# Position bias moved into the first experts' stage, transposed router logits, results summed from PSUM, equal score pieces

## The diff under test

Four edits. (1) `stage_distance` is dissolved: its loads come first in moe0; the first norm runs on VectorE ahead of the logits, its transposes and products on TensorE during routing, the second norm, SiLU and transposes are dealt out over the 39 turns of the expert loop, and the last product comes right after the loop. (2) The logits are made with experts on partitions (4 groups of 512 tokens), get their bias on ScalarE, and are turned back by 16 small products. (3) After the loop VectorE makes the leaky part itself and adds shared outputs straight from PSUM, with four banks in turn. (4) Score rows over 512 keys are cut in equal halves.

```diff
@@ moe0, TensorE @@
-            for t in range(NT):
-                out = m.O[0][:, t * E:(t + 1) * E]
-                for c in range(DC):
-                    nc.tensor.matmul(out, m.XT[:, c, t * P:(t + 1) * P], wt[:, c, :], start=(c == 0), stop=False)
-                last = nc.tensor.matmul(out, gb[:, t // QB, :], wg[:, :], start=False, stop=True)
+            for n in range(NG):
+                for c in range(DC):
+                    last = nc.tensor.matmul(m.SH[n][0:E, :], wt[:, c, :], m.XT[:, c, n * GRP:(n + 1) * GRP],
+                                            start=(c == 0), stop=(c == DC - 1))
+                last.then_inc(lined, 1)
+            for t in range(NT):
+                pe.wait_ge(lined_sb, t // 4 + 1)
+                last = nc.tensor.matmul(m.O[0][:, t * E:(t + 1) * E], logits_t[:, t * P:(t + 1) * P], m.ident[0:E, 0:E],
+                                        start=True, stop=True)
...
+            pe.wait_ge(dist_loaded, 128)
+            for t in range(QB):
+                pe.wait_ge(smooth0, t + 1)
...
+                    last = nc.tensor.transpose(spare[t % 2][:, c * P:(c + 1) * P], far_b.h[:, t, c * P:(c + 1) * P], m.ident[:, :])
...
+                    last = nc.tensor.matmul(spare[t % 2][:, 0:D], far_b.ht[:, c, t * P:(t + 1) * P], w1[:, c, :],
...
@@ turn_rows(s) of the loop, TensorE @@
+                if TURN_AT <= s < TURN_AT + QB:
+                    t = s - TURN_AT
+                    pe.wait_ge(smooth1, t + 1)
+                    for c in range(DC):
...
+                        last = nc.tensor.transpose(m.T[s % 2][:, at:at + P], far_b.h[:, t, c * P:(c + 1) * P], m.ident[:, :])
@@ moe0, ScalarE @@
             turn_scalar(nc, act_, m, m.XT, turned, freed)
+            norm_scalar(nc, act_, kn[0], stats0, rooted0, QB)
+            act_.wait_ge(biased, 1)
+            nc.scalar.copy(bias[:, 0:B], m.O[1][0:E, 0:B]).then_inc(biased_sb, 1)
...
+                nc.scalar.activation(logits_t[:, n * GRP:(n + 1) * GRP], m.SH[n][0:E, :], ACT.Identity,
+                                     bias=bias[:, 2 * n // NG:2 * n // NG + 1]).then_inc(lined_sb, 1)
...
+            for t in range(QB):
+                act_.wait_ge(normed0, t + 1)
+                nc.scalar.activation(far_b.h[:, t, :], far_b.h[:, t, :], ACT.Silu).then_inc(smooth0, 1)
...
@@ the loop, ScalarE @@
+                    nc.scalar.copy(far_b.ht[:, :, t * P:(t + 1) * P], m.T[s % 2][:, D:2 * D]
+                                   .rearrange("p (c n) -> p c n", c=DC)).then_inc(dist_copied1, 1)
...
-            for n in range(1, NG):
-                leak_shared(n)
-                if n >= 2:
-                    keep_shared(n - 1)
-            keep_shared(NG - 1)
+                if s == ROOT_AT:
+                    norm_scalar(nc, act_, kn[1], stats1, rooted1, QB)
+                if NORM_AT <= s < NORM_AT + QB:
+                    t = s - NORM_AT
+                    act_.wait_ge(normed1, t + 1)
+                    nc.scalar.activation(far_b.h[:, t, :], far_b.h[:, t, :], ACT.Silu).then_inc(smooth1, 1)
@@ after the loop, VectorE @@
-                    dve.wait_ge(all_out, t + 1)
                     dve.wait_ge(back_in[t // 2], 32 * K)
-                    for c in range(K):
...
+                    if n == 0:
+                        dve.wait_ge(all_out, t + 1)
+                        shared = shared_out[:, t, :]
+                    else:
+                        dve.wait_ge(all_down, t + 1)
+                        shared = m.TO[t % 4][:, 0:D]
+                    nc.vector.scalar_tensor_tensor(m.Y[:, t, :], back[:, t, 0, :], k.w2[:, t, 0:1], shared,
+                                                   ALU.mult, ALU.add).then_inc(summed_up, 1)
...
@@ cond1 @@
-    if cosine:
-        stage_distance(nc, m, d, loads)
     stage_project_norm(nc, m, name + "_in", w.front, m.X, tokens_in, m.XT, g_in, (g_loaded, 16), loop_at + 4096,
-                       also=None if cosine else loads)
+                       also=loads)
@@ attention loops, TensorE @@
-                    for lo in range(0, L, 512):
-                        hi = min(lo + 512, L)
+                    off = row_offset(L)                  # 0 if L <= 512 else 512 - L // 2
+                    cuts = (0, L) if L <= 512 else (0, L // 2, L)
+                    for lo, hi in zip(cuts, cuts[1:]):
+                        out = m.S[k % 2][:, off + lo:off + hi]
```

More of the change, by code:

```diff
@@ L126 @@
 NORM_BYTES = 640
[L129 to L158, removed]
 def stage_setup(nc, m, d):
@@ L202, in stage_moe0 @@
     g = m.sb("moe0_g", [64, B], F32, r + 96)
-    gb = m.sb("moe0_gb", [64, B, P], F32, r + 128)
-    r += 128 + B * P * 4
+    bias = m.sb("moe0_logit_bias", [E, 8], F32, r + 128)
+    r += 160
     k = Parts()
@@ L239, in stage_moe0 @@
     where_row = m.sb("moe0_where_row", [P, NK, P], BF16, r)
+    logits_t = m.sb("moe0_logits_t", [E, B * S], F32, r)
     r += NK * P * 2
@@ L258, in stage_moe0 @@
     leak_all = [m.sb(f"moe0_shared_leak{i}", [P, GRP], F32, r + 12288 + 2048 * i) for i in range(2)]
-    r += 8 * 2048
+    shared_out = m.sb("moe0_shared_out", [P, 4, D], F32, r + 16384)
+    r += 8 * 2048 + 4096
     back = m.sb("moe0_back", [P, NT, K, D], F32, r)
     r += NK * 1024
-    small, weights, shared_weights, turned, freed, g_wide, logits, steps, exped, made = (m.sem("moe0_" + s) for s in (
-        "small_loaded", "weights_loaded", "shared_loaded", "turned", "freed", "g_wide", "logits", "steps", "exped", "made"))
+    small, weights, shared_weights, turned, freed, biased, biased_sb, lined, lined_sb, logits, steps, exped, made = (m.sem("moe0_" + s) for s in (
+        "small_loaded", "weights_loaded", "shared_loaded", "turned", "freed", "biased", "biased_sb", "logit_rows", "logit_rows_sb", "logits", "steps", "exped", "made"))
     hots, ranked, spotted, sorted_, owned, listed, placed = (m.sem("moe0_" + s) for s in (
@@ L273, in stage_moe0 @@
     back_in = [m.sem(f"moe0_back_in{i}") for i in range(NT // 2)]
+    far_b = Parts()
+    far_b.h = m.sb("dist_h", [P, QB, D], F32, r)
+    far_b.ht = m.sb("dist_ht", [P, DC, S], F32, r + 8192)
+    r += 16384
+    w0, b0, g0, b1, g1 = (m.sb(f"dist_row{i}", [P, D], F32, r + i * 1024) for i in range(5))
+    r += 5 * 1024
+    w1 = m.sb("dist_w1", [P, DC, D], F32, r)
+    w2 = m.sb("dist_w2", [P, DC, HEADS], F32, r + 2048)
+    b2 = m.sb("dist_b2", [HEADS, 8], F32, r + 2176)
+    far = m.sb("dist_pos", [P, QB], F32, r + 2208)
+    far_b.out = m.sb("dist_out", [HEADS, S + P], F32, r + 2240)
+    r += 2240 + (S + P) * 4
+    kn = [norm_buffers(m, r + i * NORM_BYTES, f"dist_n{i}") for i in range(2)]
+    (dist_loaded, dist_made, posed, stats0, rooted0, normed0, smooth0, dist_turned0, dist_copied0, mixed, mixed_sb, shifted, stats1,
+     rooted1, normed1, smooth1, dist_turned1, dist_copied1, headed, headed_sb, dist_stored) = (m.sem("dist_" + s) for s in (
+         "loaded", "made", "posed", "stats0", "rooted0", "normed0", "smooth0", "turned0", "copied0", "mixed", "mixed_sb", "shifted",
+         "stats1", "rooted1", "normed1", "smooth1", "turned1", "copied1", "headed", "headed_sb", "stored"))
+    SHIFT_AT, STATS_AT, ROOT_AT, NORM_AT, TURN_AT = 1, 4, 13, 15, 20
+    spare = (m.T[1], m.O[0])
     CONSTANTS = 7
@@ L284, in _ @@
             sp.dma_start(g[:, :], d["cond_t"]).then_inc(small, 16)
+            row = lambda v: v.rearrange("(a n) -> a n", a=1).broadcast_to([P, D])
+            for dst, src in ((w0, d["L1_cond_w0"].rearrange("a n -> (a n)")), (b0, d["L1_cond_b0"]), (g0, d["L1_cond_g0"]),
+                             (b1, d["L1_cond_b1"]), (g1, d["L1_cond_g1"])):
+                sp.dma_start(dst[:, :], row(src)).then_inc(dist_loaded, 16)
+            sp.dma_start(w1[:, :, :], d["L1_cond_w1"].rearrange("(c p) n -> p c n", p=P)).then_inc(dist_loaded, 16)
+            sp.dma_start(w2[:, :, :], d["L1_cond_w2"].rearrange("(c p) n -> p c n", p=P)).then_inc(dist_loaded, 16)
+            sp.dma_start(b2[:, 0:1], d["L1_cond_b2"].rearrange("(n a) -> n a", a=1)).then_inc(dist_loaded, 16)
             for e in (E, E + 1) + tuple(range(E)):
@@ L294, in _ @@
                 sp.wait_ge(stored[i], 16 * len(range(i, TS, STORES)))
+            sp.wait_ge(headed_sb, 2)
+            sp.dma_start(d["distance"], far_b.out[:, :]).then_inc(dist_stored, 16)
+            sp.wait_ge(dist_stored, 16)
         @block.gpsimd
         def _(pool):
+            nc.gpsimd.iota(far[:, :], pattern=[[P, QB]], base=0, channel_multiplier=1,
+                           allow_small_or_imprecise_dtypes=True).then_inc(dist_made, 1)
+            nc.gpsimd.memset(far_b.out[:, 0:P], FAR).then_inc(dist_made, 1)
             nc.gpsimd.iota(number[:, :], pattern=[[1, P]], base=0, channel_multiplier=0,
@@ L350, in shared_down @@
                     q = 4 * n + t
-                    if q >= 2:
-                        pe.wait_ge(all_out, q - 1)
+                    if n == 0:
+                        if q >= 2:
+                            pe.wait_ge(all_out, q - 1)
```

(121 more changed lines are left out.)

100 lines of the change are left out of this document (12 added, 88 removed).

## What the kernel has to compute

```python
# first mixture of experts (E=8, top 2 of 8, plus 2 shared experts that every token uses)
logits = (x @ wt.T + repeat(g @ wg.T)) / 2            # g: one row for each batch
scores = softmax(logits); topk_w, topk_idx = top_k(scores, 2); topk_w /= topk_w.sum()
y = sum over the 2 chosen e of topk_w * ((leaky(x @ w_gate[e]) * (x @ w_up[e])) @ w_down[e])
y = y + (leaky(x @ sw_gate) * (x @ sw_up)) @ sw_down

# bias by distance, made from weights alone, used by layer 1's attention with 16 heads (cond1)
h = silu(ln(pos @ w0 + b0, g0)); h = silu(ln(h @ w1 + b1, g1)); h = h @ w2 + b2

# scores of a causal row of 128 queries against L = 128 ... 1024 keys, in three attention stages
sim = q @ k.T + bias; attn = softmax(sim)
```

## Where the time went without the edit

| | |
|---|---|
| median of 3 runs | 3309.34 us (3306.02 to 3314.08) |
| profiled execution: its own time, its span | 3299.75 us, 3298.0 us |
| granted TensorE clock, mean | 0.94 of full |
| PE busy | 2958.7 us (90%) |
| DVE (VectorE) busy | 1885.2 us (57%) |
| ACT (ScalarE) busy | 1581.1 us (48%) |
| POOL (GpSimd) busy | 359.9 us (11%) |

### Profiler output for the unedited kernel

How to read it: one execution, slowest core, us unless ns; L and a number is a source line. 1 busy time by engine, 2 the same in 40 slices (tenths; PEclk the granted TensorE clock), 3 DMA queues, 4 the chain that set the end, 5 groups by cost and what they waited for, 6 DMA issues and landing times. The chain is left out here.

```text
span 3298.0 us, 50153 instructions
## 1 busy us (share of the span) xinstructions
PE 2958.7 (90%) x17227; PEld 2078.5 (63%) x17227; DVE 1885.2 (57%) x4565; ACT 1581.1 (48%) x3848; POOL 359.9 (11%) x681
## 2 busy tenths in 40 slices
PE   6887999899999998846799999997999999959996
PEld 5645666556777777424477777764477777736674
DVE  3355555346777766857577777445577777432223
ACT  1412555435666661734466666333466666213332
POOL 1550000001111100000000000000011111012222
PEclk7987999999999999877899999998999999979998
DMA  3455442154444420012622222003644443341112
GB/s 98 131 137 79 53 54 28 54 162 161 130 147 141 127 85 26 0 31 65 190 73 78 70 66 71 23 2 109 213 142 139 132 152 106 116 152 34 33 34 91
DMA packets 242483, 308.25 MB, mean 93 GB/s; under 512 B 27261, under 2 KB 185085, under 8 KB 242096
## 3 DMA queue, kind: packets, MB, share of 16 engines
q1 hardware_dynamic: 235082, 285.50, 30.3%
q0 software_dynamic: 7152, 19.54, 2.1%
HBM read 231.31 MB, written 73.21 MB: 92 GB/s over the span
## 5 line engine op out<-in xcount | busy, mean ns | idle before, releaser
L2289 ACT ACTIVATE cond_p<-cond_p,cond_negm 128x128 f32<-128x128 f32 (+7 forms) x768 | 593.0, 775 | 415.0 <-DVE cond_negm L2320 414.3
L2270 PE MATMUL ps_o<-cond_pt,cond_v 128*64 128x256 f32 (+1 forms) x3840 | 478.1, 370 | 4.9
L2248 PE MATMUL ps_s<-cond_k_high,cond_q_high 128*128 128x512 f32 (+3 forms) x1152 | 441.0, 389 | 16.3 <-DVE cond_negm L2320 8.2
L2320 DVE CUSTOM_DVE_ANT_0 cond_p<-ps_s,cond_side,cond_null_scores 128x128 f32<-128x128 f32 (+7 forms) x512 | 403.9, 811 | 29.8 <-PE ps_s L2250 23.9
L2250 PE MATMUL ps_s<-cond_k_both,cond_q_both 128*128 128x512 f32 (+3 forms) x1152 | 388.9, 350 | 0.0
L2260 PE MATMUL ps_t<-ident,cond_p 128*128 128x128 f32 x2304 | 348.7, 281 | 6.8 <-ACT cond_pt L2294 4.8
L2270 PEld LDWEIGHTS ps_o<-cond_pt,cond_v 128*64 128x64 f32 x3840 | 237.3, 136 | 167.7 <-issue 69.7
L2260 PEld LDWEIGHTS ps_t<-ident,cond_p 128*128 128x128 f32 x2304 | 249.8, 140 | 105.8 <-issue 77.4
L1392 ACT ACTIVATE attn_pt<-ps_t 128x512 f32<-128x512 f32 (+3 forms) x384 | 172.7, 490 | 251.1 <-PE ps_t L1353 196.5
L2248 PEld LDWEIGHTS ps_s<-cond_k_high,cond_q_high 128*128 128x128 f32 x1152 | 221.0, 192 | 48.8 <-DVE cond_negm L2320 20.9
L2328 DVE COPY cond_pt<-ps_t 128x512 f32<-128x512 f32 (+1 forms) x240 | 140.4, 585 | 167.6 <-PE ps_t L2260 165.9
(11 more groups left out here) (476 smaller groups left out, 4704.8 us busy)
## 6 DMA issues: line engine op xcount, KB each, us to landing
mqa_q_halves<-cond_q_cut SPq DMA_DIRECT2D x96, 512.0 KB, 4.7
cond_q_both<-mqa_q_halves SPq DMA_DIRECT2D x384, 128.0 KB, 3.2
cond_q_high<-mqa_q_halves SPq DMA_DIRECT2D x192, 128.0 KB, 3.0
cond_side<-in_fside_16xSxS SPq DMA_DIRECT2D x32, 512.0 KB, 6.9
moe_experts<-in_L_ffn_W SPq DMA_DIRECT2D x16, 1024.0 KB, 12.4
cond_side<-in_fside_16xSxS SPq DMA_DIRECT2D x32, 448.0 KB, 5.6
cond_side<-in_fside_16xSxS SPq DMA_DIRECT2D x32, 384.0 KB, 5.1
cond_side<-in_fside_16xSxS SPq DMA_DIRECT2D x32, 320.0 KB, 4.6
```

What stands on the lines that cost most here:

```text
L2248: nc.tensor.matmul(m.S[k % 2][:, lo:hi], c32(a.Q1[i][:, h, s * P:(s + 1) * P]), c32(a.K1[:, keys]), start=True, stop=False)
L2270: last = nc.tensor.matmul(sums[u % ON][h * HD:(h + 1) * HD, s0 * P:2 * P], a.V[:, b * QB + kb, :], PT[c % PT_SLOTS][:, (2 * h + s0) * P:(h ...
L2289: nc.scalar.activation(p, p, ACT.Exp, bias=negm[u % SMALL][:, r:r + 1], scale=-1.0, accum_out=rsum[u % SMALL][:, r:r + 1]).then_inc(exped, 1)
L2320: nc.vector.tensor_tensor_reduce(out=probs(u, r, 0, q + 1), in0=m.S[k % 2][:, 0:L], in1=toep_back(u, h, L) if cosine else a.side[h][:, SID ...
```

## A guess before measuring

TensorE was taken to bound the expert and attention loops, and the gathers to pace moe0's tail. Distance blocks -59, moe0 together 0 and score pieces -5 summed to -64, so 3245 us; predicted 3246 us, range 3234 to 3264.

## On the chip

Run time went down by 1.6%.

| | before | after |
|---|---|---|
| median, lowest to highest (4 runs each, same chip) | 3307.81 us (3306.02 to 3314.08) | 3256.95 us (3253.02 to 3264.79) |
| ratio, 95% interval | | 0.9843 (0.9829 to 0.9857) |
| profiled execution: its own time, its span | 3299.75 us, 3298.0 us | 3256.38 us, 3254.6 us |
| mean granted clock | 0.94 | 0.948 |

The kernel is 51 us faster. The execution profiled before lies 8 us under its own median, so the two traces differ by 43 us and not by 51.

What follows compares the result with a forecast made beforehand.

Steps and rivals of the forecast that it cites:

- distance blocks: Ahead of cond1: dissolving the stage takes off its 60.9 us, loads under the next norm may give back 2; about -59.
- ahead of the logits: Start of moe0: fewer weight loads, against ScalarE's wait for the first norm's statistics; -2 us.
- routing: In moe0: distance transposes and products queue on TensorE ahead of the sorting products, so the loop starts some 3 us later.
- expert loop: In moe0: added copies, SiLUs, table loads, transposes and ScalarE's waits for VectorE's norm cost an estimated 8 us.
- tail: End of moe0: with ScalarE out, only the last two tiles' sums are left behind the last gather; about -9 us.
- Equal score pieces: Attention loops: equal halves save perhaps 0.06 us in each of 96 rows of 640 keys; -5 us.
- The strongest way to end slower: Expert loop: distance work stalls every turn across three engines; even 2 us for each of 39 turns makes only 3323 us.

## Review

### Why the prediction held, and the term that it missed

Forecast: 3246 us, range 3234 to 3264. Measured: 3256.95, a ratio of 0.9843 (0.9829 to 0.9857) and 51 us less. The direction and the range held; the likeliest value was 11 us too low. **The main cause of the gain is that the distance blocks no longer stand alone ahead of cond1.** There the first 9.2 us went by until the loads had landed, and then every engine waited for the others, at a granted clock of 0.63 of full on the mean, that is partly at 1.2 and partly at 2.4 GHz. With the change, the stretch between the feed-forward's last matmul and the projection's first falls from 87.2 to 29.5 us. With only the distance work put back there the kernel took 3295.85 us, 39 us more than the changed one. The 57.7 us are thus not free: the same run ended the first experts' stage at 190.3 us, the changed kernel at 207.5, so the work costs 17.2 us where it now stands (14.6 by a second trace of the same code in that stage, which ended it at 204.9).

That the time fell inside the range is in part luck. In the traces the terms missed by +1.3 (distance blocks), +0.4 (ahead of the logits), +3.3 (routing), -4.2 (expert loop) and +11.2 us (tail), and the cheap loop hid part of the tail.

Point by point:

- **The distance blocks, forecast -59:** -57.7 in the trace. Right: the blocks' 60.9 us are gone, and 3.2 come back in what is left of the stretch, where 2 had been allowed for the loads; VectorE now waits 2.9 us there for a load.
- **The stretch ahead of the logits, forecast -2:** -1.6, but as the sum of two larger effects. Making the logits with experts on partitions is alone worth 9.4 us (VectorE reads them at 28.5 us and not at 37.9 when the distance work is elsewhere). The distance norm takes 7.8 of these back: ScalarE waits 9.66 us for its statistics before it comes to the logits' bias, though the products for the logits are done at 24.5. Both effects had been named, neither was sized; that the small sum came out so near is luck.
- **The distance products ahead of the sorting ones, forecast +3 from the logits to the start of the loop:** +6.3, so that the first expert rows are turned 4.7 us later than before (+6.3 less the 1.6 gained ahead of the logits). The mechanism was right and its price was twice the forecast. With the sorting products ahead of all but two tiles of the distance products the loop started 6.9 us earlier and the kernel took 3248.68 us, a ratio of 0.9826 (0.9810 to 0.9842); about 5 us of the 7.1 that the stage gained are the order's, as part of routing already ran 1.8 us earlier in that trace.
- **The expert loop, forecast +8:** +3.8, from the loop's first expert product to the first gather (68.9 to 72.7 us). TensorE was still busy for 61.3 of 64 us in the middle of it, with VectorE at 33.3 and ScalarE at 44.8. The forecast was twice what was measured: most of the dealt-out work found the idle time that it needed on the other two engines.
- **The tail after the loop, forecast -9 by taking ScalarE out of the sums: this is the step that failed.** It measured +2.2 us (56.6 to 58.8 from the first gather to the end of the stage), and with this one edit undone it took 57.7, and the kernel 3253.38 us. The forecast took ScalarE's late copies for the thing that held the sums back, from two rows that show the last gather and VectorE's last block of sums and no line of ScalarE. ScalarE was itself held back. In the run of 32 gathers that GpSimd issues one after another, TensorE's signals reach their reader late from about the 16th gather on: before, three of ScalarE's copies waited 17.7 us in all with an unseen releaser; after, four of VectorE's sums waited 19.5 us in the same way, two of them starting some 23 us after the matmuls that they needed. Another reader does not help. It is not the gathers' landing that is waited for: ScalarE's copies wait for TensorE alone, and with the edit undone they still waited 21.1 us for it, in three waits. With GpSimd made to pause after each four gathers, none of these sums waited for TensorE any more, and the four that had started at 174.9, 184.1, 192.5 and 193.9 us started at 167.3, 168.2, 174.1 and 175.0. But the pauses moved the last gather from 188.0 to 198.4 us, so that the stage ended at 206.5, and the kernel took 3258.0 us (3247.58 to 3259.37), no less than the changed one. So that the signals come late during the gathers is shown; what they cost in all is not.
- **Equal score pieces, forecast -5 over three loops (0.06 us in each of 96 rows, which makes 5.8):** the one loop whose length repeats gained 2.1 us (470.9 to 468.8), or 0.07 us a row, in line with that. In the whole time it is not seen: with the pieces of 512 and the rest put back the kernel took 3253.93 us (3253.02 to 3261.02).
- **The strongest way to end slower, distance work stalling each of the loop's 39 turns by 2 us:** the whole loop grew by 3.8 us, 0.1 a turn.

Why signals are late during the gathers is not settled. Two explanations are ruled out. One is that the matmuls themselves ended late: TensorE ran its products in the order of the program, and later ones from 171.4 and from 178.4 us, while the signals of the matmuls of 166 to 170 us were seen at 184 and 192. The Trainium skill, "Perfetto Trace Analysis", section "Summary: the profiler window per engine type", says that the end shown for a TensorE instruction is an estimate and that the propagation of its semaphore update is not shown. The trace agrees that something is hidden there; its size here is told by the reader's wait. The other is the loading of instructions. DMA queues of the changed kernel from 148 to 207 us (packets, MB, share of 16 engines):

```profile
q0 software_dynamic: 1536, 4.20, 24.4%
...
q8 instruction: 1, 0.02, 0.1%
q14 instruction: 1, 0.01, 0.1%
```

Two such packets in 59 us are few for four late signals of up to 23 us, and the kernel before had none: from 140 to 197 us its trace has the gathers' queue alone, and the same kind of wait. The Trainium skill, "Runtime: NRT & Kernel Launch", section "Instruction fetch mechanics", says that a sequencer fetches its instructions by a DMA queue of its own, in blocks of 16 KiB; the 0.02 MB packet agrees with that, the 0.01 MB one is smaller. The cause stays open: the runs show that the delay comes with a long unbroken run of gathers and goes when the run is broken every four.

### What to carry to other kernels

A block of small steps in which each engine waits for the next can be dealt out over a stage bound by one engine; here that was worth 39 us of a length of 60.9. Count its price at every place where it stands in a shared in-order queue: here ahead of the logits' bias on ScalarE (7.8 us) and ahead of the sorting products on TensorE (about 5 us, won back by changing the order). When a reader of PSUM waits long after the matmul's end, look at what ended its wait before giving the work to another engine; if it has no visible releaser and GpSimd issues a long run of indirect gathers meanwhile, the other engine may wait as well, as it did here.

### What the runs showed of the hardware

- In the tail, TensorE's semaphore updates reached VectorE and ScalarE up to about 23 us after the matmuls while GpSimd issued an indirect gather every 1.25 us (0.95 busy, 0.30 between two). After 7 gathers they were still prompt (0.04 us at 156.94); the first late one, by 2.9 us, was seen after 16. Held back, they came 7 to 9 us apart (waits of 8.13 and 7.39 us, and twice 8.03 with ScalarE as reader); the last two seen came 1.4 us apart, once the gathers had ended. VectorE's signals to TensorE were on time (0.05 us at 171.41 and 193.00) all the while.
- With pauses of 2.1 us after each four gathers none of the sums waited for TensorE.
- At the full clock (1.00), products of a 640-key row stepped at 0.15 us each in pieces of 320, against 0.23 and 0.11 in pieces of 512 and 128 before; the gain of the equal cut, 2.1 us in a loop of 471, is small beside the variation of the other loops.
